# A selective-scan and attention kernel on eight cores: feature stores spread over four steps, wide sums, second taps of tile 2 on VectorE, x1 in one operation, half an image kept in its bank

### Which function is being tuned?

```python
x = x + mamba4(gn(x))        # this is where the change acts
x = x + global_attention(gn(x))
x = x + neighbourhood_attention(gn(x))   # twice, with two sets of weights

# mamba4: for four token orders (rows, columns, diagonals, anti-diagonals)
tn = layernorm(tokens)
xh, z = split(tn @ in_proj)
xh = silu(causal_conv4(xh) + conv_b)
dt = softplus(xh @ Wdt + b)
s  = s * exp(dt * A) + (dt * xh) * B      # 1024 tokens, 192 channels, 16 states
y  = (sum over states of s * C + xh * D) * silu(z)
feat = y @ out_proj
# the four features, put back in image order:
out = x * sigmoid((row + col + diag + anti) / 4)
```

### What was edited?

The feature stores, one burst at step 62, go out one by one beside steps 58, 60, 62 and 64, and the eight gathers that bring features back stand at other steps. `total` uses 128 instead of 64 rows of the state against the identity in all steps with nothing beside them; the last `replicate` isn't doubled. For tile 2 the second half's earlier taps are made by VectorE as for the other tiles. VectorE also takes two small operations of the first step size from GpSimd. x1 becomes (gate + sd) * xn, which is x + gate * xn less the group's mean; the mean is added in the residual of the next layer. The second half of the image sum stays in its PSUM bank. The copies of the convolution come one step earlier, but for the first.

```diff
-FEAT_AT, BACK_AT = 62, {g: kt for kt, g in enumerate([69, 70, 73, 75, 79, 81, 83, 84])}
+CV_AT = {at + (LAG if n else 1): n for at, (n, taps) in CONV_AT.items() if taps[-1] == TAPS - 1}
+FEAT_AT, BACK_AT = {58 + 2 * n: n for n in range(KT // 2)}, {g: kt for kt, g in enumerate([69, 70, 71, 72, 80, 82, 84, 85])}
-POOL_C = [26, 37, 46, 58, 61, 80, 87, 90, 93, 94]
-DEFER = [c for c in POOL_C if c % NS < NS - 1 and c + 1 not in POOL_C and c + 2 < STEPS]
+POOL_C = [34, 37, 45, 58, 61, 80, 87, 90, 93, 94]
+DEFER = [c for c in POOL_C if c % NS < NS - 1 and c + 2 < STEPS]
@@ TensorE
+            bias_row(3)                 # moved up, ahead of spreads(0, w)
-            keep_warm(3, spare[0])
+            keep_warm(5, spare[0])
             pe.wait_ge(taps_done, 3 * (TAPS - 1))
-            keep_warm(4, spare[0])
+            keep_warm(2, spare[0])
@@ project_z
+                for _ in range(2 if u == TILES else 1):
@@ replicate
-                twice = g - 1 in POOL_C and g not in SIDE
+                twice = g - 1 in POOL_C and g not in SIDE and g < STEPS - 1
@@ total
+                wide = s < NS - 1 and g + 1 not in SIDE and g not in DEFER and g - 1 not in DEFER
-                        rows = slice(0, P) if g + 1 in POOL_C and g + 1 not in SIDE else own
+                        rows = slice(0, P) if wide else own
@@ end of the loop
-            pe.wait_ge(scan_done, STEPS)
-            pe.wait_ge(pre_done, 2)
-            for h in range(2):
-                pe.matmul(half(img_ps, h)[0:C], ident[0:C, 0:C], half(img, h), start=True, stop=False)
+            pe.wait_ge(scan_done, STEPS - 1)
+            pe.wait_ge(pre_done, 1)
+            pe.matmul(img_ps[0][0:C], ident[0:C, 0:C], img, start=True, stop=False)
             total(STEPS - 1)
@@ ScalarE
-            newest_pool(0)
-            newest(0, 1)
-            newest(1, 1)
-            newest_pool(1)
+            newest_pool()
+            for j in range(TILES):
+                newest(j, 1)
...
-            for h in range(2):
-                act.wait_ge(taps_done, 2 * (h + 1) * (TAPS - 1))
-                silu_half(1, h, xh[:, 1, :])
-                act.wait_ge(pool_taps, (h + 1) * (TAPS - 1))
-                silu_half(2, h, xh[:, 2, :])
+            silu_half(1, 0, xh[:, 1, :])
+            act.wait_ge(pool_taps, TAPS - 1)
+            silu_half(2, 0, xh[:, 2, :])
+            act.wait_ge(taps_done, 4 * (TAPS - 1))
+            silu_half(1, 1, xh[:, 1, :])
+            act.wait_ge(w_ld, 16 * 4)
+            take_bc(0, 0, spare[0])
+            act.wait_ge(taps_done, 5 * (TAPS - 1))
+            silu_half(2, 1, xh[:, 2, :])
             nc.scalar.preload_act_table_set(LN_EXP)
-            act.wait_ge(w_ld, 16 * 4)
-            for h in range(2):
-                take_bc(0, h, spare[h])
+            take_bc(0, 1, spare[1])
@@ VectorE
+            dve.reciprocal(sd[:, :], grstd[:, :])
+            dve.tensor_copy(kept.mean[:, :], gm[:, 0:1])
...
-            for j in range(DVE_TILES):
+            for j in range(TILES):
                 earlier_taps(j, 1)
...
             for h in range(2):
                 dve.wait_ge(gate_done, h + 1)
-                dve.tensor_tensor(half(xg, h), half(gate, h), half(xn, h), ALU.mult).then_inc(xg_done, 1)
-                dve.wait_ge(xg_done, h + 1)
-                dve.wait_ge(x_back, 16)
-                dve.tensor_tensor(half(x1, h), half(xg, h), half(xs, h), ALU.add).then_inc(x1_done, 1)
+                dve.scalar_tensor_tensor(half(x1, h), half(gate, h), sd[:, :], half(xn, h), ALU.add, ALU.mult).then_inc(x1_done, 1)
@@ attention, VectorE, residual(t)
-                dve.tensor_tensor(x[:, bass.ts(t, P)], x1[:, bass.ts(t, P)], ps_v[0:C, 0:P], ALU.add).then_inc(x2_done, 1)
+                dve.scalar_tensor_tensor(x[:, bass.ts(t, P)], x1[:, bass.ts(t, P)], mean[:, :], ps_v[0:C, 0:P], ALU.add, ALU.add).then_inc(x2_done, 1)
```

More of the change, by code:

```diff
@@ L100 @@
     x1: object
+    mean: object
     bst: object
@@ L153, in mamba @@
         grstd = sb("m_grstd", [C, 1])
+        sd = sb("m_sd", [C, 1])
         idx = sb("m_idx", [P, KT], U32)
@@ L185, in mamba @@
         gat, xr = fe, [crow[0:C, h, :] for h in range(2)]
-        img = fe[0:C].rearrange("c k i o -> c (k i o)")[:, 0:L]
+        img = fe[0:C].rearrange("c k i o -> c (k i o)")[:, 0:HALF]
         e_sp, r_sp = tmp[:, 0, :], tmp[:, 1, :]
         back = cw[:, :, :, :].rearrange("p i t o -> p (i t o)").rearrange("p (k i c) -> p k i c", k=KT, i=2)
-        gate, xg = dtx[0:C, 0, :], dtx[0:C, 1, :]
+        gate = dtx[0:C, 0, :]
         acc = ps("m_acc", [P, L])
@@ L201, in mamba @@
         var_ps = [half(acc, 0), half(acc, 1), half(acc, 1), dA[:, HALF:L]]
-        lnb_ps = [b[0:CB, 0:2 * DI] for b in (*spare, half(crep, 1), half(acc, 0))]
+        lnb_ps = [b[0:CB, 0:2 * DI] for b in (*spare, half(crep, 1), half(crep, 0))]
         plain = [dt[:, 1 + n, :] for n in range(TAPS - 1)]
-        img_ps = dA[:, 0:L]
         x_in = sem("m_x_in")
-        x_back = sem("m_x_back")
         gdev_in = sem("m_gdev_in")
@@ L302, in mamba @@
         gate_done = sem("m_gate_done")
-        xg_done = sem("m_xg_done")
         x1_done = sem("m_x1_done")
@@ L317, in dA_half @@
             return dA[:, (q % DA_RING) * HALF:(q % DA_RING + 1) * HALF]
+        img_ps = [dA_half(FIRST[STEPS - 1] + 2), work]
         def b_loads(g):
@@ L381, in _ @@
                     store_c(1)
[L382 to L386, removed]
                 sp.wait_ge(dBx_done, g - R_RING)
@@ L390, in _ @@
                     load_c(g - 1)
-            sp.wait_ge(dBx_done, STEPS - 1)
-            sp.dma_start(xs, d["x"]).then_inc(x_back, 16)
+                if g in FEAT_AT:
+                    n = FEAT_AT[g]
+                    sp.wait_ge(fe_done, n + 1)
+                    sp.dma_start(d["feat"][2 * n * P:2 * (n + 1) * P].rearrange("(k p) c -> p k c", p=P),
+                                 fe[:, 2 * n:2 * n + 2, :, :].rearrange("p k i c -> p k (i c)")).then_inc(feat_out, 16)
             sp.wait_ge(feat_out, 16 * (KT // 2))
@@ L464, in _ @@
             bias_row(2)
+            bias_row(3)
             for w in range(2):
                 spreads(0, w)
-            pe.wait_ge(wln_done, 3)
+            pe.wait_ge(wln_done, BR)
             turn_tokens(1)
-            pe.wait_ge(lrs_done, 1)
-            bias_row(3)
             center(1)
             pe.wait_ge(pad_set, 2)
-            pe.wait_ge(wln_done, BR)
             pe.wait_ge(tn_done, 1)
@@ L524, in project_z @@
                     pe.wait_ge(z_done, u)
-                for h in range(2):
-                    mm = pe.matmul(z_bank(u)[LO * h:LO * h + LO], w_ln[:, 2 * t + i, DI + LO * j:DI + LO * j + LO],
-                                   seq[:, 2 * t + i, PAD + HALF * h:PAD + HALF * (h + 1)], start=True, stop=True)
+                for _ in range(2 if u == TILES else 1):
+                    for h in range(2):
+                        mm = pe.matmul(z_bank(u)[LO * h:LO * h + LO], w_ln[:, 2 * t + i, DI + LO * j:DI + LO * j + LO],
+                                       seq[:, 2 * t + i, PAD + HALF * h:PAD + HALF * (h + 1)], start=True, stop=True)
                 mm.then_inc(z_mm, 1)
@@ L600, in image, with image_back @@
                 return mm
-            def image_back(h, i, dst):
+            def image_back(h, i, dst, stop):
                 for k in range(KT // 2):
@@ L607, in image_back @@
                         mm = pe.matmul(out.rearrange("c (h w) -> c h w", w=HW), back[:, KT // 2 * h + k, 1, :],
-                                       ident[:, :].rearrange("p (h w) -> p h w", w=HW)[:, :, ::-1], start=False, stop=k == KT // 2 - 1)
+                                       ident[:, :].rearrange("p (h w) -> p h w", w=HW)[:, :, ::-1], start=False, stop=stop and k == KT // 2 - 1)
                     else:
@@ L693, in beside @@
                         pe.wait_ge(back_in[h], 16 * (KT // 2))
-                        image_back(h, 0, work)
+                        image_back(h, 0, work, False)
                         pe.wait_ge(near_mm, h + 1)
@@ L697, in beside @@
                     if k == 3:
-                        image_back(h, 1, work).then_inc(pre_mm, 1)
+                        image_back(h, 1, work, h == 0).then_inc(pre_mm, 1)
             for u in range(2):
@@ L724, in last_tile @@
                 for h in range(2):
-                    mm = image(h, k, half(img_ps, h), [TILES - 1], part, m == 1 and k == 1)
+                    mm = image(h, k, img_ps[h], [TILES - 1], part, m == 1 and k == 1)
                     if m and k == 1:
@@ L766, in newest, with newest_pool @@
                 nc.scalar.mul(half(xh[:, j, :], h), half(start[j], h), prm[:, 0, j, PRM_W + TAPS - 1:PRM_W + TAPS]).then_inc(newest_done, 1)
-            def newest_pool(h):
-                act.wait_ge(first_mm, TILES * (h + 1))
+            def newest_pool():
+                act.wait_ge(first_mm, TILES)
                 for n in range(TAPS - 1, -1, -1):
```

(47 more changed lines are left out.)

### What does the profiler show before the change?

One profiled execution on the slowest core, in us unless ns is written; L12 is line 12 of the kernel. 1 busy time (PEld: TensorE's weight loads), 2 busy tenths in 40 slices (PEclk: granted clock), 3 DMA queues, 4 the chain that ended last, 5 costly groups with the idle time before them and its releaser, 6 DMA issues. The chain is left out here.

```text
span 553.9 us, 8788 instructions; the slowest of 8 cores (543.6 to 553.9 us)
## 1 busy us (share of the span) xinstructions
PE 460.6 (83%) x3320; PEld 217.2 (39%) x3320; DVE 424.5 (77%) x419; ACT 298.5 (54%) x565; POOL 346.8 (63%) x228
## 2 busy tenths in 40 slices
PE   5898797989987865899767555998599999998996
PEld 4332121222221211354111111342267777886884
DVE  2373999999999999999999999899534347543651
ACT  1388696586464574755577433245135518762473
POOL 4435999949996899999789999997110043000400
PEclk9799899999998999999989999899879999999999
DMA  6602974745775885685966578793060000000000
GB/s 149 165 3 55 235 186 116 188 112 143 184 193 137 192 201 151 153 215 150 216 160 150 151 180 195 179 241 96 1 238 1 1 2 2 1 1 1 2 2 15
DMA packets 22298, 65.99 MB, mean 119 GB/s; under 512 B 5088, under 2 KB 7200, under 8 KB 22000
## 3 DMA queue, kind: packets, MB, share of 16 engines
q1 hardware_dynamic: 21232, 63.78, 45.9%
q0 software_dynamic: 768, 1.57, 1.6%
q10 hardware_dynamic: 256, 0.08, 0.1%
HBM read 63.91 MB, written 1.51 MB: 118 GB/s over the span
## 5 line engine op out<-in xcount | busy, mean ns | idle before, releaser
L1066 POOL TENSOR_TENSOR m_dBx<-m_dtx,m_brep 128x1024 f32<-128x1024 f32 x95 | 223.8, 2380 | 23.1 <-DVE m_hst L1195 15.2
L825 ACT ACTIVATE m_dA<-m_dt,m_aneg 128x512 f32<-128x512 f32 x180 | 119.2, 684 | 127.6 <-DVE m_hst L1199 97.7
L508 PE MATMUL m_crep<-m_bcs,m_pickf 64*64 64x512 f32 x712 | 98.1, 624 | 55.7 <-DVE m_hst L1175 55.7
L1199 DVE TENSOR_TENSOR_SCAN m_hst<-m_dA,m_dBx 128x1024 f32<-128x1024 f32 x60 | 136.9, 2282 | 1.8 <-POOL m_dBx L1066 1.4
L564 PE MATMUL m_acc<-m_hst,ident 64*64 64x512 f32 (+1 forms) x768 | 106.6, 612 | 4.1 <-DVE m_hst L1175 2.2
L1175 DVE TENSOR_TENSOR m_hst<-m_hst,m_crep 128x1024 f32<-128x1024 f32 x86 | 103.1, 1199 | 5.5 <-PE m_crep L508 4.9
L1745 POOL COPY t_xw<-t_xnp 97x100 f32<-97x100 f32 (+2 forms) x66 | 15.9, 294 | 101.0 <-DVE t_xnp L1871 101.0
L508 PEld LDWEIGHTS m_crep<-m_bcs,m_pickf 64*64 64x64 f32 x712 | 19.0, 132 | 122.0 <-DVE m_hst L1175 103.0
L564 PEld LDWEIGHTS m_acc<-m_hst,ident 64*64 64x64 f32 (+1 forms) x768 | 30.5, 136 | 64.4 <-issue 52.7
L1206 DVE TENSOR_TENSOR_SCAN m_hst<-m_dA,m_hst,m_dBx 128x512 f32<-128x512 f32 x30 | 38.5, 1283 | 1.1
L1202 DVE TENSOR_TENSOR_SCAN m_hst<-m_dA,m_dBx 128x512 f32<-128x512 f32 x30 | 36.5, 1218 | 0.2 <-POOL m_dBx L1066 0.2
(11 more groups left out here) (268 smaller groups left out, 713.9 us busy)
## 6 DMA issues: line engine op xcount, KB each, us to landing
m_brep<-bc SPq DMA_DIRECT2D x190, 256.0 KB
m_crow<-bc SPq DMA_DIRECT2D x20, 256.0 KB, 5.7
t_table<-in_table SPq DMA_DIRECT2D x1, 1526.0 KB, 8.2
t_table<-in_table SPq DMA_DIRECT2D x1, 1045.5 KB, 10.4
m_brep<-in_x SPq DMA_DIRECT2D x2, 384.0 KB, 3.9
feat<-m_fe SPq DMA_DIRECT2D x4, 192.0 KB, 2.9
m_hst<-in_w_in SPq DMA_DIRECT2D x1, 672.0 KB
m_cw<-in_convw SPq DMA_DIRECT2D x1, 672.0 KB, 8.2
```

The costliest lines, as they stand in the source:

```text
L508: return pe.matmul(dst[LO * i:LO * i + LO], pickf[rows, at, i:i + 1].broadcast_to([LO, LO]), half(bcs[rows, t, :], h), start=True, stop=True)
L825: nc.scalar.activation(dA_half(q), half(dt[:, i % DT_RING, :], h), ACT.Exp, scale=aneg[:, t, j, s:s + 1]).then_inc(dA_done, 1)
L1066: pool.tensor_tensor(dBx[:, g % B_RING, :], dtx[:, i % DTX_RING, :], brep[:, g % R_RING, :], ALU.mult).then_inc(dBx_done, 1)
L1199: dve.tensor_tensor_scan(out, dA[:, a:a + L], inp, 0.0, ALU.mult, ALU.add).then_inc(scan_done, 1)
```

### How fast was the old version?

| what | value |
|---|---|
| time, median of 3 (lowest to highest) | 553.29 us (552.51 to 554.41) |
| the profiled execution's own time, and its span on the slowest core | 555.71 us, 553.9 us |
| spans of the eight cores | 543.6 to 553.9 us |
| mean granted TensorE clock of the cores | 0.968 to 0.980 of full speed |
| PE, DVE, ACT, POOL busy | 83%, 77%, 54%, 63% |
| DVE busy in 60 to 80, 180 to 200, 280 to 300 us | 19.27, 19.93, 19.72 of 20 us |
| one step's sum on PE: 64-row form, 128-row form | 1.04 us, 1.94 us |
| VectorE scan of 1024 tokens, product by C (mean) | 2282 ns, 1199 ns |

### What happened to the run time?

The edit saved 1.1% of the run time.

| | before | changed |
|---|---|---|
| time, median | 553.07 us (552.51 to 554.41) | 548.01 us (545.79 to 557.08) |
| ratio, 95% interval | | 0.9886 (0.9854 to 0.9919) |
| profiled execution's own time, its slowest span | 555.71 us, 553.9 us | 557.08 us, 555.3 us |

The ratio stands for 6.3 us less, between 4.5 and 8.1. In some executions of any of these kernels the cores of a die run longer at a lower granted clock, and ratios and mean spans leave such executions out. In the profiled execution of the changed kernel the start-up of cores 6 and 7 ran some 9 us late; it is read on cores 0 to 5.

What follows compares the result with a forecast made beforehand. The prediction took VectorE to bound the scan loop, busy nearly all the time, so gains lay in the start-up and turn chains: 553.3 - 2.8 - 3.5 - 0.5 = 546.5 us, range 542.5 to 550.5.

Steps and rivals of the forecast that it cites:

- Start-up, 2.8 us forecast: Chain before the scan loop, to about 57 us: 2.0 us off, plus 0.8 for the earlier weight row and two moved operations.
- the projection's first half didn't wait for the later taps: Start-up: VectorE ends tile 2's taps about 44.2 instead of 41.9, but the projection's first half no longer waits for them.
- the evacuation follow 2.0 us earlier: Start-up: evacuation of the projection's second half, at 48.76 before, should start near 46.8; 2.0 us taken off.
- Turn, 3.5 us forecast: Chain from scan loop into attention part: replication 0.9, image matmul 1.2 and x1 sum 1.4 us, together 3.5 us.
- The x1 operation: Turn: the sum x1 takes one operation of 0.69 us per half instead of two, 1.4 us off.
- 0.9 us for the doubled replication: Turn: the last step's 16 replication matmuls took 1.95 us while VectorE stood; half of that, 0.9 us, goes.
- 1.2 for the image matmul: Turn: two image matmuls took 1.96 us ahead of the last sum; with one, issued earlier, 1.2 us goes.
- Loop, 0.5 us forecast: Scan loop, to about 391 us: VectorE keeps its work, ten products stay on GpSimd; net gain 0.5 us.
- the wait for replicated rows: Scan loop: VectorE waited 4.9 us for replicated rows on the core read, 1.1 us of it in the last step.
- fewer clock dips and the moved stores: Scan loop: these give a net 0.5 us; wide sums, 1.94 instead of 1.04 us, fit under a 3.5 us step.
- the way to 567 us: Loop at half clock: wide sum and replication take about 5.7 us against 3.5; a dozen such steps add over 20 us.

### Why the prediction held, and where its terms were off

The forecast was 546.5 us, 6.8 us less: 2.8 in the start-up, 3.5 in the turn from the scan to the attention part, 0.5 in the scan loop. Measured were 548.0 us and a ratio of 0.9886 (0.9854 to 0.9919), 6.3 us less. The total came close in part by luck, because two terms were too large and one too small. The main cause is not one thing: in the mean span of the eight cores, which fell by 6.2 us, the start-up and the turn together gave 3.5 us and the edits in the loop 2.7. The ratios, each against the kernel before beside it, say the same: 0.9886 for the whole change, 0.9946 (0.9925 to 0.9967) with the loop's edits taken back.

**Start-up, 2.8 us forecast, 1.6 to 1.8 measured.** With this part alone the mean span fell by 1.6 us and the first scan came 1.8 us earlier. Three pieces add up to it. The projection's first matmul came 2.4 us earlier in the median: three scalings of 1.84 us had gone from ScalarE, the fourth weight row was made earlier, and the projection's first half didn't wait for the later taps, as forecast. From there to ScalarE's second evacuation it took 6.38 us instead of 5.43. This is the step that failed: the forecast had the evacuation follow 2.0 us earlier, and on the core read it came 1.21 us earlier, because the new order put tile 2's silu and a table load of 1.28 us behind a first evacuation that waited 2.08 us for TensorE, while the taps had been ready for 1.9 us. And from that evacuation to the first scan it took 9.30 us instead of 9.66. With ScalarE's old order kept, and all else changed, the middle piece was 5.43 us again and the way from the projection to the first scan 15.00 us instead of 15.68, on every core: the new order costs 0.7 us.

The last piece has another source than the number of operations, as VectorE does more there than before. In the kernel before, VectorE's two additions for the first step size took 1.33 and 1.25 us while GpSimd had its own operation; with that work on VectorE they take 0.68 each. The Trainium skill, page "SBUF — State Buffer", section "SBUF: two separate sides", says that VectorE and GpSimd share a port pair as an exclusive lock, which a VectorE operation with two SBUF inputs takes against GpSimd operations that read SBUF. The trace agrees: an addition that reads SBUF twice took 1.33 us beside GpSimd and 0.68 without it.

**Turn, 3.5 us forecast, 2.53 measured on every core.** The x1 operation was sized right (1.31 us against 1.4). The other two terms, 0.9 us for the doubled replication and 1.2 for the image matmul, were added, though they lie on the same stretch of TensorE; together they gave 1.21 us. This is the second step that failed. The last sum is released by TensorE's queue behind GpSimd's last product: its sum, the one image matmul left, the last sum. VectorE's wait for the replication is covered by that. With the doubling put back alone, the turn stayed at 12.00 us. There the sum of step 93 had moved behind the replication, so what the doubling cost in the old order stays open; the image matmuls' own time fell from 1.96 to 1.10 us.

**What the turn gave was partly lost behind it.** With the turn's part alone the mean span fell by 1.7 us of the 2.5, and the ratio was 0.9981 (0.9954 to 1.0007). Some cores then ran the last layer with a stretch at the lower of the clock's two levels, a mean of 0.91 against 1.00 between 500 and 538 us, and took 2.9 us longer over the same work. That was so on 21 of 64 cores in kernels with the shorter turn and on none of 16 with the old one, of which one had a stretch half as long. The forecast had no such step. Why a given core meets it wasn't found, and that the shorter turn brings it is argued from these counts alone.

**Loop, 0.5 us forecast, 1.5 to 2.7 measured.** I took the loop for full because VectorE was busy in it for 19.3 to 19.9 of 20 us in the three stretches read, and looked at the wait for replicated rows only. Two edits carry it: the moved stores, which the forecast had in its 0.5 us, and GpSimd's moved product, which it passed over. The feature stores in one burst held up the rows of B, GpSimd waited up to 5.4 us for them and VectorE 2.7 on that core; with the burst put back alone, the interval there went from 2.45 to 3.40 us and the mean span gained 4.9 us instead of 6.2, a difference of twice its standard error. And busy time hid a wait: the scan of step 31, counted as busy for 3.70 us, takes 2.29 when GpSimd is idle. With GpSimd's product put back from step 34 to 26, the scan took 3.69 us again, and with the neighbouring intervals counted this loses 0.9 us. This scan is one of six that read both operands from SBUF; the others read their decay from PSUM, and none of them took over 2.51 us, GpSimd busy or not. The lock in the Trainium skill's page "SBUF — State Buffer", section "SBUF: two separate sides", would have this scan wait for GpSimd's end. The trace agrees: GpSimd ended at 160.32 us and the scan at 162.47, 2.15 later, where the scan alone takes 2.29. Against these gains stands about 0.5 us that the earlier copies of the convolution cost (the interval at step 14 grew from 3.31 to 4.45 us, that at 16 shrank from 3.97 to 3.31).

The loop also lost time, of which the forecast had nothing. With GpSimd's products at steps 34 and 45 instead of 26 and 46, the five intervals from scan 45 to 50 took 18.5 us on the mean of 40 cores, against 17.5 on 32 cores with the old steps; in the changed kernel's own trace it was 19.9, and 23.8 on core 0:

```profile
195.19 2.36 POOL L1059 TENSOR_TENSOR m_dBx<-m_dtx,m_brep 128x1024 f32<-128x1024 f32 x1 [3.12 <-DMA m_brep<-bc]
...
216.23 2.29 DVE L1202 TENSOR_TENSOR_SCAN m_hst<-m_dA,m_dBx 128x1024 f32<-128x1024 f32 x1 [1.08 <-POOL m_dBx L1059]
...
220.85 2.29 DVE L1202 TENSOR_TENSOR_SCAN m_hst<-m_dA,m_dBx 128x1024 f32<-128x1024 f32 x1 [1.22 <-POOL m_dBx L1059]
...
226.30 1.22 DVE L1178 TENSOR_TENSOR m_hst<-m_hst,m_crep 128x1024 f32<-128x1024 f32 x1 [3.16 <-PE m_crep L506]
```

GpSimd had waited 3.12 us for rows of B and then worked without a pause, VectorE waited for it, TensorE stood idle with them, and its clock fell to the lower level (a mean of 0.57 between 217 and 229 us), so that VectorE waited 3.16 us more. Of these 40 cores the eleven on which GpSimd had stood idle over 1.3 us between steps 37 and 45 took 18.6 to 23.8 us, while with the old steps up to 3.3 us of idle time went with 16.8 to 18.6 on all cores but one. No run has this move alone, so its price of about 1 us is not shown by itself.

**Wide sums and the clock.** The forecast gave 0.5 us to "fewer clock dips and the moved stores". The clock's dips between 60 and 80 us, seen on all eight cores before (0.86 to 0.92), are gone on four of eight after. With narrow sums put back alone they are gone on six of eight, the loop isn't longer and the ratio is 0.9903 (0.9876 to 0.9929). So the wide sums aren't the cause: the first of them runs at 79 us. What is left of the loop's edits ahead of the dip is the doubled projection of z in the first step, behind which TensorE's idle time before the next replication is shorter (1.87 instead of 2.65 us on the core read). It was not tried alone. Where the dips are fewer the first seven intervals took 23.3 instead of 24.1 us on the mean of 32 cores each. The risk that a wide sum in a half-clock stretch makes a step longer, forecast as the way to 567 us, never had its condition: in the five profiled kernels with wide sums no wide sum ran in a low-clock stretch of the loop, on any of 40 cores.

### What carries over to other kernels?

Two savings found in different waits can be one saving when the same queue serves both: follow the engine that releases the last wait and add up only its own work. An engine that is busy 99% of the time can still be waiting: compare the duration of one instruction with that of its twins before calling it full. When an operation is moved, count how far its engine still runs ahead: an engine without that lead passes a late transfer on. And a burst of stores on the queue that feeds the loop is worth spreading even if nothing waits for the stores.

### What did the runs show of the hardware?

- A VectorE scan of 1024 tokens with both inputs in SBUF took 2.29 us alone and 3.67 to 3.73 while a GpSimd multiplication ran at its start (up to 4.58 us at step 65). Scans with their decay in PSUM took 2.28 us with GpSimd busy beside them.
- With a gain of 2.5 us ahead of the attention part, a third of the cores lost 2.9 us in a stretch of lower granted clock some 120 us later.
- In the first steps of the loop the clock fell on all 32 cores with 1.08 us of TensorE work ahead of the gap before the next replication (2.65 us on most), and stayed up on 27 of 48 with 1.94 us of work there.
- The turn took 11.99 to 12.04 us on all but one of 64 cores, the loop 324 to 332 us: short chains repeat to hundredths of a microsecond, the loop does not.
